# A decoder layer on eight cores: the causal mask taken behind the exponentials and most subtractions of the maximum moved to GpSimd

## The chip, the cores and the metric

The kernel runs on the 8 cores of one Trainium2 chip, with no transfer between cores. The metric is device time in microseconds, that of the slowest core. Each core has TensorE (PE in the profile), VectorE (DVE), ScalarE (ACT), GpSimd (POOL) and SyncE (SP, here used for DMA).

## The reference

One pre-norm decoder layer on x of shape (4, 512, 128):

```
x = x + attn(layernorm(x))            # 16 heads of 8 features
x = x + xattn(ctx, ctx, layernorm(x)) # 77 context rows, one head of 128
x = x + ffn(layernorm(x))             # a layernorm of its own, attn_w, 8 experts by position, gelu

# attn, for each head
R_hat  = (1 + exp(v)) / (1 + exp(v - w * |i - j|))
scores = relu(q @ k.T) * R_hat
scores = where(j > i, -inf, scores)
attn   = softmax(scores / sqrt(8)) @ val        # then @ Wo + bo

# ffn, behind x_attn = xn @ attn_w.T + attn_b + flat
h   = gelu(x_attn @ w1[e] + b1[e]);  eo = h @ w2[e] + b2[e]
out = gelu(eo @ next_w.T + next_b)
```

The attention is over all 512 rows of a batch element.

## The kernel before

**Tiling.** A pair of cores takes one batch element. Each core has two own tiles of 128 query rows, A and B, and the four 128-row key tiles in "slots" in its own order. Heads are worked four at a time (r = 0 to 3, on 32-row groups of TensorE). There are 8 units: units 0 to 3 ("ax" units) cover query tile A with two key tiles, X and A; units 4 to 7 ("B" units) cover query tile B with three key tiles. Of the key tiles in a unit the last is the diagonal one. Unit 7 is `LAST` and is written out by hand, head by head.

**One unit passes through these steps.**
- `scores(u)` (PE, L1014): q times k into PSUM banks 0 to 3. From unit 1 on it waits until all of unit u-1's scores have been weighted (`gated`), as it overwrites them.
- `gates(u)` (DVE, L697; `last_gate` L734 for unit 7): a TENSOR_TENSOR_REDUCE for each head (and, in ax units, for each key tile) multiplies by the weight R_hat, writes to `zbuf` and leaves the running maximum in `m_ax` or `m_b`. The profile calls it CUSTOM_DVE_ANT_0, with a DVE_READ_ACCUMULATOR2 behind it. B units start from the maximum over X in `m_xb`, which `x_tops` (ACT, L500) copies from `m_ax`, scaled by a flag, once units 0 to 3 are gated.
- `shifts(u)` (DVE, L753; `last_shift` L746): relu, and the maximum subtracted, in place in `zbuf`: two SCALAR_TENSOR_TENSOR of 128x512 in an ax unit, four TENSOR_SCALAR of 128x384 (one a head) in a B unit.
- `turn_unit(u, k)` (PE, L1038; `turn_last` L1062): four transposes into PSUM bank 4 or 5. On the diagonal tile a bf16 product of the identity and `causal_b` (0 or -1e30), accumulated in the same bank (L1057, L1071), masks the scores ahead of the exponential.
- `prob(u, k)` (ACT, L507; `last_prob` L516): the exponential, PSUM to `probT` in SBUF.
- `values(u)` (PE, L1101): `probT` times the values, with a ones column for the sum, one unit late; then `o_copy`, `turn_context` and `ctx_save` bring the result to `ctx_ax` or `ctx_b`.

**The order of work** is written out by hand on each engine, with semaphores; each engine runs its list in order. PE's loop body for unit u (L1227 to L1250) is `scores(u + 1)`, `values(u - 1)`, `turn_unit(u, 0)`, `turn_unit(u, 1)`, `turn_context(u - 1)`, in a B unit `turn_unit(u, 2)`, and then a small product of the cross-attention. ACT's (L594 to L619) is

```
o_copy(u - 1); stages of tile A marked "early"; x_tops() at u == G - 1
prob(u, 0); factors("ax") at u == G; prob(u, 1); ctx_save(u - 1); prob(u, 2) in a B unit
```

ACT's first Exp table load ends just ahead of the first exponential. DVE's loop is `gates(u)`, a "mid" stage, `shifts(u)`.

**GpSimd's list** (L289 to L408): constants, two reciprocal roots, `mask_gate(0..3)` (an affine select on the weights), `mask_q(1..3)`, `res_bo` (residual plus bias, for both tiles), `awT_s`, `merge_ax` (L360: how far each maximum lies below the common one), stage `context` of tile A (L383: the two parts of the attention of tile A scaled and added, after unit 5's shifts), `merge_b`, and in the tail the reciprocal roots of four layer norms, `attn_rstd` (128x1) and `xout_rstd` (128x2, L400: one root for each of two norms), in the order attn A, xout A, attn B, xout B.

**The tail** (PE L1252 to L1287, DVE L893 to L926): for each tile output projection, cross-attention (`xscore`, `xmax`, `xprob`, `xprob_turn`, `xprob_copy`, `xout`), `xout_add`, stats, `fnorm` and `flat` (the two normalised copies), `fnorm_turn`, `xattn`, `xattn_copy`, then `up`, `hidden` (gelu), `next`, `act` (gelu), `y`. The biases of the last product come as `out_b` (L994 to L1001: b2 times next_w, plus next_b by a second product) and are added by `next_bias` (L1190). `keep_warm` (L933) issues products that nobody reads.

**DMA.** SP issues all loads in a row at the start; the weights' strips are written to and read back from DRAM. The change moves no DMA.

## Time and profile before

| | us |
|---|---|
| median of three runs | 62.1 (62.08 to 62.39) |
| the profiled execution's own time | 62.61 |
| its span, slowest core (core 0) | 60.6 |
| spans of cores 0 to 7 | 60.6, 59.7, 60.2, 59.1, 60.2, 59.0, 60.3, 59.1 |
| mean granted TensorE clock, each core | 1.000 |
| busy: PE / DVE / ACT / POOL | 51.7 / 40.5 / 36.5 / 17.1 |

The span runs from the first to the last instruction of a core; the profiled execution's own time is 2.0 us longer. Even cores (0, 2, 4, 6) and odd cores hold different query tiles. Times in the rows below count from the span's start.

### The profile page before, as it was taken

What the parts mean: (1) busy time and instruction counts of PE and PEld (TensorE: products, weight loads), DVE (VectorE), ACT (ScalarE), POOL (GpSimd) and SP (SyncE); (2) the same over time, 40 slices, a digit from 0 to 9 for tenths busy, and PEclk for the clock granted to TensorE, in tenths of its full rate; (3) what the DMA queues carried; (4) which work ended last, traced back from release to release, by engine and by line L of the source; (5) the groups of instructions that cost most, each with busy time, mean ns of one, the idle gap of its engine ahead of it and who ended that gap; (6) DMA issues with size and microseconds to landing.
All of it is one profiled execution on the core that took longest, in us unless ns stands there. A gap on an engine that the chain in (4) does not pass through costs nothing.

```text
span 60.6 us, 1513 instructions; the slowest of 8 cores (59.0 to 60.6 us)
## 1 busy us (share of the span) xinstructions
PE 51.7 (85%) x527; PEld 40.7 (67%) x527; DVE 40.5 (67%) x183; ACT 36.5 (60%) x97; POOL 17.1 (28%) x40
## 2 busy tenths in 40 slices
PE   0899798959999997693999999999999798996920
PEld 0899595949978781562655648788589647995910
DVE  0047915599999995089999999994837846544010
ACT  0813999899999382381283663766941676731710
POOL 5807522399267028200010800023000800300000
PEclk9999999999999999999999999999999999999999
DMA  0696601568795599787995000000000000000101
GB/s 0 179 209 164 226 1 36 22 126 92 134 141 53 92 283 263 121 119 128 258 370 235 19 0 11 0 0 0 0 0 0 0 5 0 11 0 0 43 0 43
DMA packets 6347, 5.13 MB, mean 85 GB/s; under 512 B 450, under 2 KB 5954, under 8 KB 6340
## 3 DMA queue, kind: packets, MB, share of 16 engines
q1 hardware_dynamic: 6052, 4.83, 37.3%
q10 hardware_dynamic: 288, 0.21, 1.1%
q8 instruction: 4, 0.07, 0.5%
q14 instruction: 3, 0.02, 0.1%
HBM read 4.85 MB, written 0.19 MB: 83 GB/s over the span
## 4 chain that ended last, share of the span: by engine, by line
PE 65%; DVE 12%; DMA 7%; issue 5%; ACT 4%; POOL 1%; ACTq 1%; DVEq 0%
PE bank L1053 11%; DMA small<-in_small 7%; PE bank L1034 6%; PE bank L1029 5%; PE bank L1114 4%; PE bank L1120 4%; DVE zbuf L728 4%; PE bank L1204 4%; PE bank L1187 3%; DVE zbuf L716 3%; PE bank L1069 3%; PE bank L936 3%; PE bank L1009 2%; PE bank L1057 2%; ACT probT L513 2%
## 5 line engine op out<-in xcount | busy, mean ns | idle before, releaser
L513 ACT ACTIVATE probT<-bank 128x512 f32<-128x512 f32 x17 | 9.9, 594 | 2.0 <-PE bank L1057 1.0
L1053 PE MATMUL bank<-ident,zbuf 128*128 128x128 f32 x68 | 9.5, 279 | 0.3
L936 PE MATMUL bank<-ident 128*128 128x128 f32 x36 | 7.7, 376 | 1.7 <-POOL ident L295 1.7
L1053 PEld LDWEIGHTS bank<-ident,zbuf 128*128 128x128 f32 x68 | 7.4, 141 | 2.1 <-issue 1.1
L728 DVE CUSTOM_DVE_ANT_0 zbuf<-bank,gate,m_xb 128x384 f32<-128x384 f32 x12 | 6.7, 613 | 2.3 <-ACT m_xb L503 2.3
L936 PEld LDWEIGHTS bank<-ident 128*128 128x128 f32 x36 | 6.9, 283 | 1.8 <-POOL ident L295 1.7
L528 ACT COPY o_sb<-bank 128x256 f32<-128x256 f32 (+1 forms) x7 | 2.3, 325 | 7.7 <-PE bank L1114 5.3
L716 DVE CUSTOM_DVE_ANT_0 zbuf<-bank,gate 128x128 f32<-128x128 f32 x28 | 6.2, 283 | 0.7 <-PE bank L1029 0.7
L430 ACT ACTIVATE gate<-range_ax,neg_v,small 128x256 f32<-128x256 f32 x12 | 6.3, 597 | 0.0
L760 DVE SCALAR_TENSOR_TENSOR zbuf<-zbuf,m_ax 128x512 f32<-128x512 f32 x8 | 5.2, 692 | 0.1
L417 ACT ACT_TABLE_LOAD x3 | 3.8, 1283 | 1.7 <-PEq L1349 1.7
L1034 PE MATMUL bank<-kT,q_m 32*128 32x384 f32 x32 | 3.7, 533 | 1.0 <-DVE m_b L728 1.0
L765 DVE TENSOR_SCALAR zbuf<-zbuf,m_b 128x384 f32<-128x384 f32 x12 | 4.2, 415 | 0.1
L400 POOL TENSOR_TENSOR t_rstd<-t_rstd,mhalf 128x2 f32<-128x2 f32 x2 | 1.4, 700 | 9.2 <-DVE t_rstd L800 9.2
L1029 PE MATMUL bank<-kT,q_m 32*128 32x128 f32 x64 | 2.9, 294 | 0.8 <-DVE m_ax L716 0.7
L1114 PE MATMUL bank<-probT,v_all 128*9 128x128 f32 x64 | 2.7, 274 | 0.9 <-issue 0.9
L567 ACT ACTIVATE hid<-bank,side 128x128 f32<-128x128 f32 x8 | 2.3, 368 | 1.7 <-PE bank L1187 1.7
L340 POOL TENSOR_SCALAR q_m<-q_all,mask_c 128x384 f32<-128x384 f32 x3 | 2.7, 905 | 2.0 <-ACT q_all L453 2.0
L1029 PEld LDWEIGHTS bank<-kT,q_m 32*128 32x128 f32 x64 | 2.2, 185 | 1.5 <-issue 1.3
L1114 PEld LDWEIGHTS bank<-probT,v_all 128*9 128x9 f32 x64 | 1.3, 89 | 2.6 <-issue 2.3
L657 DVE BATCH_NORM_STATS2 stats<-res 128x6 f32<-128x128 f32 x4 | 0.9, 276 | 2.9 <-DMA res<-in_rows 2.9
L1187 PE MATMUL bank<-xat,w 128*128 128x128 f32 x16 | 2.2, 279 | 0.6 <-issue 0.6
(187 smaller groups left out, 114.2 us busy)
## 6 DMA issues: line engine op xcount, KB each, us to landing
gate<-strip_scratch SPq DMA_DIRECT2D x8, 256.0 KB, 10.9
gate_near<-strip_scratch SPq DMA_DIRECT2D x1, 512.0 KB, 7.4
w2T<-in_w2T SPq DMA_DIRECT2D x1, 512.0 KB, 8.8
w<-in_w SPq DMA_DIRECT2D x1, 512.0 KB, 8.9
side<-in_side SPq DMA_DIRECT2D x1, 448.0 KB, 5.7
wproj<-in_proj SPq DMA_DIRECT2D x1, 192.0 KB, 4.1
side<-in_side SPq DMA_DIRECT2D x1, 174.0 KB, 5.1
res<-in_rows ACTq DMA_DIRECT2D x1, 128.0 KB, 3.3
```

The source lines that it names most:

```text
L430: nc.scalar.activation(gate[:, u, r, 0:2 * P], range_ax[:, :], ACT.Sigmoid, bias=neg_v[:, g:g + 1], scale=small[:, SM_W + g:SM_W + g + 1]) ...
L513: nc.scalar.activation(probT[:, u % 2, k * 512:(k + 1) * 512], bank_of_turn(n), ACT.Exp).then_inc(exped, 1)
L716: last = dve.tensor_tensor_reduce(zbuf[:, u % ZBUFS, z:z + P], bank[:, r, k * P:(k + 1) * P], weight[:, ::-1], 1.0, 0.0, ALU.mult, ALU.max ...
L728: last = dve.tensor_tensor_reduce(zbuf[:, u % ZBUFS, r * 3 * P:(r + 1) * 3 * P], bank[:, r, 0:3 * P], gate[:, i, r, P:4 * P][:, ::-1], 1.0 ...
L760: dve.scalar_tensor_tensor(out=z, in0=z, scalar=0.0, in1=top, op0=ALU.max, op1=ALU.subtract).then_inc(shifted, 1)
L765: dve.tensor_scalar(z, z, 0.0, m_b[:, r, u - G:u - G + 1], ALU.max, ALU.subtract).then_inc(shifted, 1)
L936: mm(bank[:, b, 0:P], ident[:, :], ident[:, :], start=True, stop=True)
L1029: last = mm(bank[:, r, k * P:(k + 1) * P], q_m[rows_of[r], i, k * P:(k + 1) * P], kT[rows_of[r], k * P:(k + 1) * P], start=True, stop=True)
L1034: last = mm(bank[:, r, 0:3 * P], q_m[rows_of[r], i, 2 * P:3 * P], kT[rows_of[r], P:4 * P], start=True, stop=True)
L1053: last = mm(bank_of_turn(n)[:, r * P:(r + 1) * P], zbuf[:, u % ZBUFS, at:at + P], ident[:, :], start=(r == 0), stop=(r == R - 1 and not di ...
L1114: last = mm(bank[32 * r:32 * r + VW, O_BANK, k * P:(k + 1) * P], v_all[:, slot, G * r + i, :], probT[:, u % 2, k * 512 + r * P:k * 512 + ( ...
L1187: mm(bank[:, UP_BANK[t][c], 0:P], w1[:, t * FF + c * P:t * FF + (c + 1) * P], xat[:, t, :], start=True, stop=True).then_inc(done["up"][t], 1)
```

## The change

- **Mask.** `turn_unit` no longer adds `causal_b`. Instead GpSimd clears the masked part of `probT` behind the exponential: `mask_prob(u)`, an affine select of 128x512 in place, for units 0 to 6, and `mask_last_prob(r)`, 128x128, for heads 0 and 1 of unit 7 (heads 2 and 3 keep the product). `values` waits for it ahead of its last key tile.
- **Subtractions.** GpSimd takes the X half of units 2 and 3 (`shift_x`: four TENSOR_SCALAR of 128x128) and heads 0 to 2 of each B unit (`shift_head`: TENSOR_SCALAR of 128x384), unit 7's too. DVE keeps the rest. In B units each head's maximum has a semaphore count of its own (`head_gated`).
- **`x_tops`** is issued ahead of `o_copy(2)` on ACT instead of behind it.
- **Stage `context`** of tile A goes from GpSimd to DVE, behind unit 5's shift; DVE folds the flag into a SCALAR_TENSOR_TENSOR.
- **DVE's list for unit 7** is four gates and one shift, where gates and four shifts alternated.
- **`xout_rstd`** is split into two roots of 128x1: the one that `fnorm` needs first, the one that `flat` needs later, and tile A's second one behind `attn_rstd` of tile B.
- **Biases.** next_b is added by DVE as it copies `out_b` out of PSUM (a second product falls away); that addition goes ahead of `flat` of tile A. `next_bias(0)` takes the place of one `keep_warm(3, 1)`, `next_bias(1)` stays behind `w2n_products(1)`; `xattn_copy(1)` goes ahead of `y(0)`. One bank of `up` changes with it.

```diff
+    POOL_AX = (2, 3)
+    POOL_HEADS = 3
+    def vector_shifts(u):
+        return sum(2 - (v in POOL_AX) if is_ax(v) else R - POOL_HEADS for v in range(u))
+    def pool_shifts(u):
+        return sum(int(v in POOL_AX) if is_ax(v) else POOL_HEADS for v in range(u))
+    MASKED_LATE = 2
...
-        A_AT = {"context": (5, "early"), "context_sum": (6, "mid"), "context_turn": (6, "early"),
+        A_AT = {"context": (5, "late"), "context_sum": (6, "mid"), "context_turn": (6, "early"),
...
-        UP_BANK = ((1, 2, 0, TAIL_BANK), (1, 2, TAIL_BANK, 4))
+        UP_BANK = ((1, 2, 4, TAIL_BANK), (1, 2, TAIL_BANK, 4))
...
+            def shift_x(u):
+                pool.wait_ge(x_gated, POOL_AX.index(u) + 1)
+                for r in range(R):
+                    z = zbuf[:, u % ZBUFS, r * P:(r + 1) * P]
+                    last = pool.tensor_scalar(z, z, 0.0, m_ax[:, 0, r, u:u + 1], ALU.max, ALU.subtract)
+                last.then_inc(pool_shifted, 1)
+            def shift_head(u, r):
+                if u == LAST:
+                    pool.wait_ge(last_gated, r + 1)
+                else:
+                    pool.wait_ge(head_gated, R * (u - G) + r + 1)
+                z = zbuf[:, u % ZBUFS, r * 3 * P:(r + 1) * 3 * P]
+                pool.tensor_scalar(z, z, 0.0, m_b[:, r, u - G:u - G + 1], ALU.max, ALU.subtract
+                                   ).then_inc(pool_shifted, 1)
+            def mask_prob(u):
+                k = turns_of(u) - 1
+                pool.wait_ge(exped, first_turn(u) + k + 1)
+                own = probT[:, u % 2, k * 512:(k + 1) * 512].rearrange("p (r n) -> p r n", n=P)
+                pool.affine_select(out=own, in_=own, compare_op=ALU.is_ge, fill=0.0, base=0,
+                                   pattern=[[0, R], [1, P]], channel_multiplier=-1).then_inc(prob_masked, 1)
+            def mask_last_prob(r):
+                pool.wait_ge(exped, first_turn(LAST) + r + 1)
...
             mask_gate(2)
+            mask_prob(0)
+            shift_x(2)
             mask_gate(3)
+            mask_prob(1)
...
-            pool.tensor_scalar(awT_s[:, :], mat["awT"], col["ln_scale"], 1.0, ALU.mult, ALU.mult
-                               ).then_inc(aw_scaled, 1)
+            shift_x(3)
+            mask_prob(2)
...
             merge_ax()
-            stage("context", 0)
+            for u in range(G, UNITS):
+                for r in range(POOL_HEADS):
+                    shift_head(u, r)
+                mask_prob(u - 1)
+                if u == G:
+                    pool.tensor_scalar(awT_s[:, :], mat["awT"], col["ln_scale"], 1.0, ALU.mult, ALU.mult
+                                       ).then_inc(aw_scaled, 1)
             merge_b()
+            for r in range(MASKED_LATE):
+                mask_last_prob(r)
             stage("attn_rstd", 0)
-            stage("xout_rstd", 0)
+            xout_rstd(0, 1)
             stage("attn_rstd", 1)
-            stage("xout_rstd", 1)
+            xout_rstd(0, 0)
+            xout_rstd(1, 1)
+            xout_rstd(1, 0)
...
             for u in range(LAST):
+                if u == G - 1:
+                    x_tops()
                 if u >= 1:
                     o_copy(u - 1)
                 for name in a_tail(u, "early"):
                     stage(name, 0)
-                if u == G - 1:
-                    x_tops()
...
-            last_gate(0)
-            last_gate(1)
-            last_shift(0)
-            last_gate(2)
-            last_shift(1)
-            last_gate(3)
-            last_shift(2)
-            last_shift(3)
+                for name in a_tail(u, "late"):
+                    stage(name, 0)
+            for r in range(R):
+                last_gate(r)
+            last_shift(R - 1)
...
             stage("fnorm", 0)
+            stage("xmax", 1)
+            dve.wait_ge(ld_row, 16)
+            dve.wait_ge(out_b_psum, 1)
+            dve.tensor_tensor(out_b[:, :], bank[0:2, 2, 0:D], next_b, ALU.add).then_inc(out_b_ready, 1)
             stage("flat", 0)
-            stage("xmax", 1)
             stage("xattn_copy", 0)
             stage("xrec", 1)
             stage("xprob_copy", 1)
-            dve.wait_ge(out_b_psum, 1)
-            dve.tensor_copy(out_b[:, :], bank[0:2, 2, 0:D]).then_inc(out_b_ready, 1)
...
-                diagonal = k == turns_of(u) - 1
-                if is_ax(u):
-                    pe.wait_ge(shifted, shifts_before(u) + k + 1)
+                if u in POOL_AX and k == 0:
+                    pe.wait_ge(pool_shifted, pool_shifts(u) + 1)
+                elif is_ax(u):
+                    pe.wait_ge(shifted, vector_shifts(u) + (1 if u in POOL_AX else k + 1))
...
-                if diagonal:
-                    pe.wait_ge(causal_ready, 2)
-                    last = mm(bank_of_turn(n).rearrange("p (r n) -> p r n", n=P), ident_b[:, :],
-                              causal_b[:, :].rearrange("p (o n) -> p o n", o=1).to_broadcast([P, R, P]),
-                              start=False, stop=True)
...
                     for k, slot in enumerate((SLOT_X, SLOT_A)):
+                        if k == 1:
+                            pe.wait_ge(prob_masked, u + 1)
...
                     for k in range(3):
                         pe.wait_ge(exped, first_turn(u) + k + 1)
+                        if k == 2:
+                            pe.wait_ge(prob_masked, u + 1)
...
             stage("xattn", 0)
-            out_b_bias()
             stage("xprob_turn", 1)
-            keep_warm(3, 1)
+            next_bias(0)
             stage("xout", 1)
             up(0, (0, 1, 2, 3))
             w2n_products(1, (0, 1, 2, 3))
-            next_bias(0)
             next_bias(1)
```

## Rows read from the trace of the kernel before

**Rows 1.** The page's head and busy times

```profile
span 60.6 us, 1513 instructions; the slowest of 8 cores (59.0 to 60.6 us)
PE 51.7 (85%) x527; PEld 40.7 (67%) x527; DVE 40.5 (67%) x183; ACT 36.5 (60%) x97; POOL 17.1 (28%) x40
```

**Rows 2.** The chain that ended last, core 0: start us, us, what

```profile
23.83 0.92 issue
...
25.92 0.62 DVE zbuf L728
...
28.22 0.93 PE bank L1034 x8
29.14 0.56 PE bank L1114 x16
...
31.63 0.22 PE bank L1057
31.85 0.89 PE bank L1034 x8
...
35.66 0.86 PE bank L1034 x8
...
40.40 0.33 PE bank L1069 x3
...
53.01 0.64 PE bank L1197 x4
```

**Rows 3.** Waits, core 0: who waited for whom: total us, times, longest us

```profile
DVE zbuf L728 <- ACT m_xb L503: 2.3, 1, 2.3
...
PE bank L1034 <- DVE m_b L728: 1.0, 1, 1.0
...
DVE ctx_all L829 <- PE bank L1098: 0.9, 1, 0.9
```

**Rows 4.** GpSimd's groups by shape, core 0: xcount | busy us, mean ns | idle before

```profile
L332 POOL TENSOR_SCALAR_AFFINE_SELECT gate<-gate 128x512 f32<-128x512 f32 x3 | 1.9, 639 | 2.0 <-ACT gate L430 1.9
...
L354 POOL TENSOR_TENSOR res_bo<-res,side 128x128 f32<-128x128 f32 x2 | 0.9, 454 | 0.0
...
L355 POOL TENSOR_SCALAR awT_s<-side 128x128 f32<-128x128 f32 x1 | 0.4, 369 | 0.0
...
L310 POOL TENSOR_SCALAR_AFFINE_SELECT causal_f<-causal_f 128x128 f32<-128x128 f32 x1 | 0.3, 284 | 0.0
```

**Rows 5.** The three instructions of L340 on GpSimd, core 0: duration ns min/median/max

```profile
L340 POOL TENSOR_SCALAR q_m<-q_all,mask_c x3: 588/591/1537, 11.5 to 13.4; 128x384 f32<-128x384 f32 x3
```

**Rows 6.** Two groups of DVE by shape, core 0

```profile
L760 DVE SCALAR_TENSOR_TENSOR zbuf<-zbuf,m_ax 128x512 f32<-128x512 f32 x8 | 5.2, 692 | 0.1
L765 DVE TENSOR_SCALAR zbuf<-zbuf,m_b 128x384 f32<-128x384 f32 x12 | 4.2, 415 | 0.1
```

**Rows 7.** Timeline of core 1, GpSimd and then DVE: start us, us

```profile
15.78 0.64 POOL L332 TENSOR_SCALAR_AFFINE_SELECT gate<-gate_near 128x512 f32<-128x512 f32 x1 [0.73 <-DMA gate_near<-strip_scratch]
16.38 1.75 POOL L354 TENSOR_TENSOR res_bo<-res,side 128x128 f32<-128x128 f32 x2
...
15.82 2.01 DVE L760 SCALAR_TENSOR_TENSOR zbuf<-zbuf,m_ax 128x512 f32<-128x512 f32 x2
```

**Rows 8.** Timeline of core 0 in units 1 to 3

```profile
16.27 1.29 DVE L760 SCALAR_TENSOR_TENSOR zbuf<-zbuf,m_ax 128x512 f32<-128x512 f32 x2
...
23.73 0.22 POOL L365 TENSOR_TENSOR below_m<-below_m,m_ax 128x16 f32<-128x16 f32 x1
...
24.31 0.28 POOL L367 TENSOR_SCALAR below<-below_m 128x16 f32<-128x16 f32 x1
```

**Rows 9.** Timeline of core 0, unit 7 and the tail

```profile
41.51 0.58 POOL L396 TENSOR_TENSOR t_rstd<-t_rstd,mhalf 128x1 f32<-128x1 f32 x1 [1.13 <-DVE t_rstd L800]
...
42.12 0.49 ACT L520 ACTIVATE probT<-bank 128x384 f32<-128x384 f32 x1 [0.24 <-PE bank L1071]
...
47.19 0.70 POOL L400 TENSOR_TENSOR t_rstd<-t_rstd,mhalf 128x2 f32<-128x2 f32 x1 [5.10 <-DVE t_rstd L800]
```

More of the change, by code:

```diff
@@ L143, in decoder_program @@
         tile_sel = row_sb[:, 0:2 * P]
-        next_b, xattn_b = (row_sb[0:1, (2 + k) * P:(3 + k) * P] for k in range(2))
+        next_b, xattn_b = row_sb[:, 2 * P:3 * P], row_sb[0:1, 3 * P:4 * P]
         w1 = sb("w1", [P, 2 * FF])
@@ L341, in mask_q @@
                                    ).then_inc(q_masked, 1)
+            def shift_x(u):
[20 more added lines that the diff above has]
+                pool.wait_ge(exped, first_turn(LAST) + r + 1)
+                own = probT[:, LAST % 2, (r * 3 + 2) * P:(r * 3 + 3) * P]
+                pool.affine_select(out=own, in_=own, compare_op=ALU.is_ge, fill=0.0, base=0,
+                                   pattern=[[1, P]], channel_multiplier=-1).then_inc(prob_masked, 1)
             mask_gate(0)
@@ L756, in shifts @@
                     dve.wait_ge(gated, u + 1)
-                    for k in range(2):
+                    for k in range(1 if u in POOL_AX else 0, 2):
                         z = zbuf[:, u % ZBUFS, k * 512:(k + 1) * 512].rearrange("p (r n) -> p r n", n=P)
@@ L816, in stage @@
             def stage(name, t):
-                if name == "context_sum" and t == 0:
+                if name == "context":
+                    dve.wait_ge(factor_ax, 1)
+                    dve.wait_ge(ctx_saved, G)
+                    whole = "p r g w -> p (r g) w"
+                    by_x, by_a = (factor[:, k, :].rearrange("p (h o) -> p h o", o=1).to_broadcast([P, H, VW])
+                                  for k in range(2))
+                    dve.tensor_tensor(part_a[:, :, :, :].rearrange(whole), ctx_ax[:, 1, :, :, :].rearrange(whole), by_a,
+                                      ALU.mult)
+                    link(dve.scalar_tensor_tensor(
+                        out=part_x[:, 0, :, :, :].rearrange(whole), in0=ctx_ax[:, 0, :, :, :].rearrange(whole),
+                        scalar=flag_a, in1=by_x, op0=ALU.mult, op1=ALU.mult))
+                    dve.tensor_tensor(ctx_all[:, 0, :, :, :].rearrange("p r g w -> p (r g w)"),
+                                      part_a[:, :, :, :].rearrange("p r g w -> p (r g w)"),
+                                      part_x[:, 0, :, :, :].rearrange("p r g w -> p (r g w)"), ALU.add
+                                      ).then_inc(done[name][t], 1)
+                elif name == "context_sum" and t == 0:
                     dve.wait_ge(done["context"][t], 1)
@@ L923, in _ @@
             stage("fnorm_copy", 1)
+            stage("xattn_copy", 1)
             stage("y", 0)
-            stage("xattn_copy", 1)
             stage("y", 1)
@@ L1065, in turn_last @@
                 pe.wait_ge(exped, n - 1)
-                pe.wait_ge(shifted, shifts_before(LAST) + r + 1)
+                await_head(LAST, r)
+                late = r < MASKED_LATE
                 for k in range(3):
                     at = r * 3 * P + k * P
-                    mm(bank_of_turn(n)[:, k * P:(k + 1) * P], zbuf[:, LAST % ZBUFS, at:at + P], ident[:, :],
-                       start=(k == 0), stop=False, is_transpose=True)
-                mm(bank_of_turn(n)[:, 2 * P:3 * P], ident_b[:, :], causal_b[:, :], start=False, stop=True
-                   ).then_inc(turned, 1)
+                    last = mm(bank_of_turn(n)[:, k * P:(k + 1) * P], zbuf[:, LAST % ZBUFS, at:at + P], ident[:, :],
+                              start=(k == 0), stop=(late and k == 2), is_transpose=True)
+                if not late:
+                    pe.wait_ge(causal_ready, 2)
+                    last = mm(bank_of_turn(n)[:, 2 * P:3 * P], ident_b[:, :], causal_b[:, :], start=False, stop=True)
+                last.then_inc(turned, 1)
             def first_values():
@@ L1184, in up @@
                         pe.wait_ge(out_b_ready, 1)
+                    if t == 0 and c == 2:
+                        pe.wait_ge(done["xprob_copy"][1], 1)
                     if t == 1 and c < FC - 1:
```

64 lines of the change are left out of this document (30 added, 34 removed).

## The prediction

> **What bounds the kernel now.** I read the busy times first: PE is busy for 51.7 of 60.6 us, DVE for 40.5, GpSimd for only 17.1 [rows 1]. Then the chain of waits in order of time. From unit 4 on PE's loop body can be followed by its scores product (L1034), which opens each: the bodies of units 4, 5 and 6 start at 28.22, 31.85 and 35.66, and unit 7's first transpose is at 40.40 [rows 2]. So a B unit takes 3.6 to 3.8 us of PE in a row, and whatever shortens or delays PE's list there moves the end one for one. The one hole in the chain is at the change from unit 3 to unit 4. PE stands 0.92 us with nothing to wait for ("issue"), in the middle of the value products of unit 2 [rows 2]; ACT's copy behind them is late, the copy of X's maxima behind that copy is late too, DVE waits 2.3 us for it and starts unit 4's gates at 25.92 [rows 2, 3]; PE then waits 1.0 us for those gates, until 28.22 [rows 2, 3]. The change strikes at this hole and at DVE's load, and pays with GpSimd's time.
>
> **X's maxima ahead.** Without the wait DVE could start unit 4 up to 2.3 us sooner, but only 1.0 us of that reaches PE [rows 3]; then PE's own list binds. So this part is worth 1.0 us at most. DVE's other relief (in a B unit one subtraction instead of four, and a subtraction pitch below the 0.415 us of its row [rows 6]) is worth nothing beyond that by itself, since PE binds in the B units already.
>
> **The mask off PE.** The product that masks (L1057) took 0.22 us of the chain in a unit [rows 2]; it falls away in seven units. In units 4 to 6, where PE binds, that is 3 x 0.22 = 0.7 us. In units 0 to 3 it is lost in the waits that follow. In unit 7 two small products go, under 0.1 us together.
>
> **GpSimd's price, step by step.** Each new piece has a row near it: the affine select of 128x512 took 0.64 us, a TENSOR_SCALAR of 128x128 0.37 [rows 4], one of 128x384 0.59 [rows 5]. max and subtract in place of two multiplications I cost the same; the bounds are 0.59 below, as no row of this shape is shorter, and above the 1.54 that one of the three took [rows 5]. That one ran beside two subtractions of DVE. The other way round on core 1, DVE's two subtractions took 2.01 us instead of 1.29 where a mask_gate had begun 0.04 us earlier, and the two res_bo behind it took 1.75 us instead of 0.9 [rows 7, 8, 4]. So these two engines exclude each other there, and each meeting costs the one that comes second the rest of the other's instruction. The gates seem exempt: two of L340's three stayed at 0.59 [rows 5].
>
> The Trainium skill, SBUF — State Buffer, section "SBUF: two separate sides", says why: the two share one pair of ports, held as an exclusive lock for the whole of an instruction, against VectorE operations in a two-port mode or with two SBUF inputs. The traces agree for the two-input subtraction. By that page a float32 TENSOR_SCALAR of DVE locks as well, which no row here isolates; by the rule the sum below stands as it is, and if only two-input operations locked, it would be 0.4 us more gain.
>
> Now GpSimd's list from unit 1 on, core 0. The mask of unit 0 can't start while DVE's pair is on, so at 17.6 [rows 8]. Then: mask 0.64; about 0.2 for unit 2's gates (an estimate); four subtractions 1.5, and 0.65 behind DVE's remaining half (half of 1.29 [rows 8]): 20.5. mask_gate(3) 0.64, mask 0.64, res_bo 0.9: 22.7. Unit 3's X half 1.5 + 0.65, mask 0.64: 25.5. merge_ax 1.2 (first step about 0.3, then 23.73 to 24.59 [rows 8]): 26.7. Three heads of unit 4, 1.8, and 0.4 behind DVE's own TENSOR_SCALAR, if that one excludes GpSimd as the two-input one does (0 if not) [rows 5, 6]: 28.9. Mask of unit 3: 29.5. A GpSimd instruction starts 0.03 to 0.04 before its forerunner's end (16.38 against 15.78 + 0.64 [rows 7]), some 0.5 in all, so about 29.0. It has no hole in this list: GpSimd binds here. PE needs this mask ahead of the second half of unit 3's values, 0.3 us long, and so ends them at about 29.4, where before they ended at 29.14 + 0.56 = 29.70 [rows 2]. Of the 1.0 us just 0.3 is left. The "issue" hole of 0.92 falls into the time in which PE would wait for unit 2's mask anyway.
>
> **Units 4 to 7.** A B unit asks GpSimd for 3 x 0.59 + 0.64 + 0.4 = 2.8 us, below PE's 3.4 to 3.6, so it catches up. From the end of an exponential to the usable mask is 0.7 us; PE has the next scores (0.89 [rows 2]) and two thirds of the values to do meanwhile, and ACT needs 0.6 for the exponential, so this is even, and I charge 0.1 us in all. DVE's new stage `context`, three operations with two inputs, holds unit 6's gates for some 0.5 us; DVE has that spare now that it does one subtraction of four: nothing. If GpSimd were late here, the price would be its lateness in full. At unit 7's first transpose PE is therefore 0.3 + 0.7 - 0.1 = 0.9 us ahead, 39.5.
>
> **Unit 7 and the tail.** The root of tile A's first norm started at 41.51, 1.1 us behind the first transpose [rows 9, 2]. Now it stands on GpSimd behind the mask of head 1, which waits for that head's exponential (42.12 + 0.49 = 42.6, 2.2 behind) and takes 0.28 [rows 9, 4]. So it starts 1.3 to 1.4 us later in relation. DVE, which waits for it, was idle for 0.9 us a little later [rows 3]; 0.3 of the rest I charge as loss, what ACT and PE hide being 0.1. Gains in the tail: of two bias products in the chain (0.64 us [rows 2]) one moves into a wait of PE, 0.3; the root of 128x1 takes 0.58 against 0.70 for 128x2 [rows 9] and starts one DVE instruction sooner, 0.2. Against them `flat` of tile A now waits for xmax of tile B, the out_b addition and a root behind that of tile B: 0.35 later. Net gain 0.15.
>
> **Sum.** 0.9 at unit 7's first transpose, up to 0.1 for its two products, - 0.3 for the root, + 0.15 in the tail: 0.8 us (0.85 with all of the 0.1). The profiled execution of 62.61 us (span 60.6) would be 61.8, with span 59.8; the median of 62.1 would be 61.3, which I forecast. At GpSimd's lower bound the list no longer binds (rival 1); at its upper one, 1.54 a head, unit 4 alone would be 2.9 us later, so the time is slower than before (rival 3 starts far below that).
>
> **Rivals.**
> 1. GpSimd keeps up (the lock seldom bites, as DVE's list shifts out of its way). For it: GpSimd is at 28% [rows 1] and only two kinds of DVE instruction are in its way. Against: the list above has no hole. Then PE has the whole 1.0 us: 62.1 - 1.5 = 60.6 us.
> 2. Everything given back: the "issue" hole, which I let vanish behind a mask wait, lands outside it (0.92 us [rows 2]), or the list ends 0.8 us later. 62.1 us, no change within 0.5%. For it: the hole has no releaser, so nothing ties it to its place.
> 3. Slower: GpSimd's B unit becomes the longest. Place: the wait of the values for the mask, once a unit. It decides from 3h + 0.64 + 0.4 above 3.6 on, h being one head's subtraction, so from h = 0.85 us. With h = 0.9 unit 4 is 0.9 us later and each of three units 0.2: 61.3 + 0.9 + 0.6 = 62.8 us. For it: h was 1.54 once [rows 5], and DVE's work in B units now meets GpSimd's all the time. Against: two of three at 0.59 beside gates, and gates fill most of DVE's time. The Trainium skill, Perfetto Trace Analysis, section "Optimizing Scalar/DVE Operations", warns that moving work between these two might not help, as they share an SBUF port.
>
> That the change doesn't do what it says I give nothing: the masks and subtractions are plainly on another engine.
>
> **Chances.** Forecast (60.9 to 61.8) 0.46; rival 1 0.25; rival 2 0.13; rival 3 0.16. A measurement of this kernel tells about 0.5% (0.3 us) from no change. Faster takes the forecast and rival 1: 0.71. Same is rival 2 less its edges: 0.12. Slower is rival 3 and a bit of rival 2: 0.17. The range reaches from rival 1 with 0.3 more of gain, 60.3, to rival 3 just short of its priced point, 62.7.
>
> **What would show it.** Right: DVE's wait for m_xb gone; GpSimd near 30 us busy, without idle time from 17.6 to 29; PE's value products of units 2 and 3 waiting for probT by an affine select; the scores product that opens unit 5's body near 31.3 instead of 31.85, unit 7's first transpose near 39.5; attn_rstd waiting for the mask, not for DVE; head subtractions of 0.6 us, and some of 0.9 to 1.0 beside DVE's. Wrong: GpSimd idle between 22 and 28 us (rival 1), an issue hole behind 29 (rival 2), head subtractions of a mean above 0.85 us (rival 3).

## The result, and the profile after

The changed kernel took 73.91 us (median of 4 runs, 73.39 to 75.37) against 62.25 for the kernel before, measured beside it: a ratio of 1.186, 95% interval 1.176 to 1.196. The forecast was 61.3 us, with a range to 62.7. It missed by 12.6 us and on the wrong side. In some executions the cores of one die run at a lower clock than the others and the time is some per cent longer: the times here are medians of all executions, the ratios and intervals leave those slow ones out, so the two need not divide out.

The page of the profile after (core 5, the slowest; the execution took 73.39 us) shows where. Below are its head, the busy times, two lines of the 40 slices and three groups of GpSimd instructions (busy us, mean ns | idle before).

```profile
span 71.7 us, 1511 instructions; the slowest of 8 cores (69.2 to 71.7 us)
...
PE 54.7 (76%) x514; PEld 42.9 (60%) x514; DVE 37.7 (53%) x172; ACT 36.9 (51%) x97; POOL 45.3 (63%) x67
...
POOL 6555207945899999999999999999340350410000
PEclk9999999999999559998579999999999999559998
...
L371 POOL TENSOR_SCALAR zbuf<-zbuf,m_b 128x384 f32<-128x384 f32 x12 | 19.0, 1596 | 0.0
...
L361 POOL TENSOR_SCALAR zbuf<-zbuf,m_ax 128x128 f32<-128x128 f32 x8 | 6.6, 829 | 0.5 <-DVE m_ax L761 0.5
...
L379 POOL TENSOR_SCALAR_AFFINE_SELECT probT<-probT 128x512 f32<-128x512 f32 x7 | 4.7, 678 | 1.6 <-ACT probT L558 1.6
```

Against [rows 1], GpSimd went from 17.1 to 45.3 us busy. It has no free slice from a quarter to seven tenths of the span, and the twelve head subtractions show no idle time ahead of them. One of these takes 1.60 us, where the forecast had 0.59; an X quarter takes 0.83 where it had 0.37. The affine select is as forecast, 0.68 for 0.64. PE's clock, full throughout before, falls to half three times on this core.

The same can be followed on core 0, whose rows stand ahead of the prediction. First GpSimd's timeline (start us, length us, engine line operation tile, xcount):

```profile
22.88 3.22 POOL L361 TENSOR_SCALAR zbuf<-zbuf,m_ax 128x128 f32<-128x128 f32 x4
26.06 0.63 POOL L379 TENSOR_SCALAR_AFFINE_SELECT probT<-probT 128x512 f32<-128x512 f32 x1
...
27.84 4.76 POOL L371 TENSOR_SCALAR zbuf<-zbuf,m_b 128x384 f32<-128x384 f32 x3
32.56 0.64 POOL L379 TENSOR_SCALAR_AFFINE_SELECT probT<-probT 128x512 f32<-128x512 f32 x1
33.20 0.45 POOL L443 TENSOR_SCALAR awT_s<-side 128x128 f32<-128x128 f32 x1
33.63 4.73 POOL L371 TENSOR_SCALAR zbuf<-zbuf,m_b 128x384 f32<-128x384 f32 x3
38.33 0.63 POOL L379 TENSOR_SCALAR_AFFINE_SELECT probT<-probT 128x512 f32<-128x512 f32 x1
```

Then PE's timeline of the same core (in brackets: idle time ahead of it, and what ended it):

```profile
33.26 0.62 PE L1183 MATMUL bank<-probT,v_all 128*9 128x128 f32 x8 [2.76 <-POOL probT L379]
33.80 1.97 PE L1120 MATMUL bank<-ident,zbuf 128*128 128x128 f32 x8
...
39.10 0.41 PE L1191 MATMUL bank<-probT,v_all 128*9 128x128 f32 x8 [0.75 <-POOL probT L379]
39.44 1.09 PE L1120 MATMUL bank<-ident,zbuf 128*128 128x128 f32 x8
...
44.46 0.41 PE L1191 MATMUL bank<-probT,v_all 128*9 128x128 f32 x8 [1.60 <-POOL probT L379]
...
47.59 0.49 PE L1132 MATMUL bank<-ident,zbuf 128*128 128x128 f32 x3
...
49.69 0.41 PE L1191 MATMUL bank<-probT,v_all 128*9 128x128 f32 x8 [1.05 <-POOL probT L379]
```

The reader is to see two lists in lock-step. GpSimd needs 4.73 + 0.63 = 5.36 us for a B unit, and PE's values behind the mask start 5.84, 5.36 and 5.23 us after one another (33.26, 39.10, 44.46, 49.69; the first of these holds the 0.45 us of `awT_s` too). PE's bodies were 3.6 to 3.8 us long before [rows 2].

From DVE's first gate (11.39 us on core 0 before, 10.41 after) to the copy of the last result the way grew by 9.6 us, from 46.98 to 56.58. Up to the end of unit 3's values it grew by 5.2 (29.70 - 11.39 = 18.3; 33.26 + 0.62 - 10.41 = 23.5), from there to unit 7's first transpose by 3.2 (47.59 - 10.41 = 37.2 against 40.23 - 11.39 = 28.8, less those 5.2), and behind it by 1.3, most of which is the wait of 49.69. The slowest core grew by 11.1 us (71.7 against 60.6). It has one more fall of the clock, in the tail: from its product of `flat` (58.91) to its last xattn (66.86) it took 7.95 us, where core 1, whose clock held there, took 6.20 (58.86 to 65.06).

### The profile page after: what moved, and what is told of

It reads as the page before. It is cut to its first block and busy times, and to the rows that moved or that the text cites. A ratio compares the mean times of both kernels' runs of the same rounds, so it can differ in the third digit from the quotient of the medians.

```text
span 71.7 us, 1511 instructions; the slowest of 8 cores (69.2 to 71.7 us)
## 1 busy us (share of the span) xinstructions
PE 54.7 (76%) x514; PEld 42.9 (60%) x514; DVE 37.7 (53%) x172; ACT 36.9 (51%) x97; POOL 45.3 (63%) x67
## 5 line engine op out<-in xcount | busy, mean ns | idle before, releaser
L371 POOL TENSOR_SCALAR zbuf<-zbuf,m_b 128x384 f32<-128x384 f32 x12 | 19.0, 1596 | 0.0
L1120 PE MATMUL bank<-ident,zbuf 128*128 128x128 f32 x68 | 11.3, 314 | 0.3
L1120 PEld LDWEIGHTS bank<-ident,zbuf 128*128 128x128 f32 x68 | 9.0, 162 | 2.0 <-issue 1.3
L997 PE MATMUL bank<-ident 128*128 128x128 f32 x34 | 7.0, 370 | 1.7 <-POOL ident L308 1.7
L1183 PE MATMUL bank<-probT,v_all 128*9 128x128 f32 x64 | 3.3, 290 | 5.3 <-POOL probT L379 5.3
L434 POOL TENSOR_TENSOR t_rstd<-t_rstd,mhalf 128x1 f32<-128x1 f32 x4 | 2.2, 552 | 7.5 <-DVE t_rstd L846 7.5
L361 POOL TENSOR_SCALAR zbuf<-zbuf,m_ax 128x128 f32<-128x128 f32 x8 | 6.6, 829 | 0.5 <-DVE m_ax L761 0.5
L1191 PE MATMUL bank<-probT,v_all 128*9 128x128 f32 x72 | 3.1, 274 | 3.8 <-POOL probT L379 3.8
L379 POOL TENSOR_SCALAR_AFFINE_SELECT probT<-probT 128x512 f32<-128x512 f32 x7 | 4.7, 678 | 1.6 <-ACT probT L558 1.6
L1183 PEld LDWEIGHTS bank<-probT,v_all 128*9 128x9 f32 x64 | 1.0, 89 | 7.6 <-POOL probT L379 6.2
L1191 PEld LDWEIGHTS bank<-probT,v_all 128*9 128x9 f32 x72 | 1.5, 89 | 5.8 <-issue 5.8
L806 DVE SCALAR_TENSOR_TENSOR zbuf<-zbuf,m_ax 128x512 f32<-128x512 f32 x6 | 4.3, 742 | 0.1
```

Source lines behind the costliest of these rows:

```text
L361: last = pool.tensor_scalar(z, z, 0.0, m_ax[:, 0, r, u:u + 1], ALU.max, ALU.subtract)
L371: pool.tensor_scalar(z, z, 0.0, m_b[:, r, u - G:u - G + 1], ALU.max, ALU.subtract).then_inc(pool_shifted, 1)
L379: pool.affine_select(out=own, in_=own, compare_op=ALU.is_ge, fill=0.0, base=0, pattern=[[0, R], [1, P]], channel_multiplier=-1).then_inc(p ...
L806: dve.scalar_tensor_tensor(out=z, in0=z, scalar=0.0, in1=top, op0=ALU.max, op1=ALU.subtract).then_inc(shifted, 1)
L997: mm(bank[:, b, 0:P], ident[:, :], ident[:, :], start=True, stop=True)
L1120: last = mm(bank_of_turn(n)[:, r * P:(r + 1) * P], zbuf[:, u % ZBUFS, at:at + P], ident[:, :], start=(r == 0), stop=(r == R - 1), is_trans ...
```

## The experiments

The ratios are to the kernel before, timed on the same chip in the same rounds, with their 95% intervals. Kernels that shared a chip: e1 to e4; e5 to e8; e9 to e12. Between these groups only the ratios can be set side by side, and with less certainty than within one.

**e1: which form of TENSOR_SCALAR costs what.** The kernel before, with 16 more GpSimd steps (and a copy ahead of them) behind its last stage, where DVE has little to do. They work on scratch tiles of their own, and the kernel takes 77.83 us with them.

```diff
+            mb = mask_c[:, 1:2]
+            link(pool.tensor_copy(bz[:, :], res[:, 0:3, :].rearrange('p q d -> p (q d)')))
+            link(pool.tensor_scalar(bz[:, :], bz[:, :], mb, 1.0, ALU.mult, ALU.mult))
+            link(pool.tensor_scalar(bz[:, :], bz[:, :], 0.0, mb, ALU.max, ALU.subtract))
+            link(pool.tensor_scalar(bz[:, :], bz[:, :], mb, 0.0, ALU.subtract, ALU.max))
+            link(pool.tensor_scalar(bz[:, :], bz[:, :], 0.0, mb, ALU.max, ALU.mult))
+            link(pool.tensor_scalar(bz[:, :], bz[:, :], 1.0, mb, ALU.mult, ALU.subtract))
+            link(pool.tensor_scalar(bz[:, :], bz[:, :], 1.0, mb, ALU.mult, ALU.mult))
+            link(pool.tensor_scalar(bz[:, :], bz[:, :], 0.0, 0.5, ALU.max, ALU.subtract))
...
```

> The kernel before with 16 extra GpSimd subtractions and scalings on a scratch tile, issued behind its last GpSimd stage, each waiting for the one ahead. Theory (the form is slow: GpSimd takes some 4 times as long per element for max with 0.0 and then a subtraction of a pointer operand as for two multiplications): the max/subtract step takes 1.5 to 1.6 us at 128x384 and 0.7 at 128x128 although DVE is nearly idle then, the mult/mult step 0.59 and 0.37. Rival (the shared port with DVE stretches them): both take 0.6 here, with DVE idle. The others tell which part is slow: the operation max, the operation subtract, or the constant ahead of the pointer.

GpSimd's timeline, core 0 (the lines of the kernel follow the order above, from L416 on max and subtract; L424 is add and mult, L425 subtract and mult, L426 max and mult, L427 is mult and mult on 128x128, L428 max and subtract on 128x128):

```profile
54.03 1.57 POOL L416 TENSOR_SCALAR bz<-bz,mask_c 128x384 f32<-128x384 f32 x1
55.70 1.58 POOL L417 TENSOR_SCALAR bz<-bz,mask_c 128x384 f32<-128x384 f32 x1
57.38 1.58 POOL L418 TENSOR_SCALAR bz<-bz,mask_c 128x384 f32<-128x384 f32 x1
59.07 1.58 POOL L419 TENSOR_SCALAR bz<-bz,mask_c 128x384 f32<-128x384 f32 x1
60.75 0.59 POOL L420 TENSOR_SCALAR bz<-bz,mask_c 128x384 f32<-128x384 f32 x1
61.42 1.50 POOL L421 TENSOR_SCALAR bz<-bz 128x384 f32<-128x384 f32 x1
...
66.30 0.58 POOL L424 TENSOR_SCALAR bz<-bz,mask_c 128x384 f32<-128x384 f32 x1
66.99 1.58 POOL L425 TENSOR_SCALAR bz<-bz,mask_c 128x384 f32<-128x384 f32 x1
68.66 1.57 POOL L426 TENSOR_SCALAR bz<-bz,mask_c 128x384 f32<-128x384 f32 x1
...
70.32 0.38 POOL L427 TENSOR_SCALAR bz<-bz,mask_c 128x128 f32<-128x128 f32 x1
70.81 0.72 POOL L428 TENSOR_SCALAR bz<-bz,mask_c 128x128 f32<-128x128 f32 x1
```

Same tile, same shape, same type: two multiplications take 0.59 us (0.69 the first time, at 53.24, while DVE still wrote `flat`), an addition and a multiplication 0.58, and every form that holds a max or a subtraction 1.50 to 1.58. It is not the pointer (0.5 in its place still takes 1.50), nor the order, nor the writing in place (out of place it took 1.57), nor DVE, which had four instructions between 54 and 60 us and none behind that. A column costs (1572 - 719) / 256 = 3.3 ns with max and subtract and (587 - 375) / 256 = 0.83 ns with two multiplications. With the quick forms the trace agrees with the Trainium skill, GPSIMD Engine Reference, section "Elementwise — side-by-side cycle accounting", where up to two operations per element cost 1.03 cycles at 1.2 GHz, an estimate of 0.86 ns a column; for max and subtract that figure is too low by a factor of nearly four here, and the measurement decides.

**e2: all subtractions back on DVE**, in the order of before, the rest of the change kept.

```diff
-    POOL_AX = (2, 3)
-    POOL_HEADS = 3
+    POOL_AX = ()
+    POOL_HEADS = 0
...
-            shift_x(2)
...
-            shift_x(3)
...
-            for r in range(R):
-                last_gate(r)
-            last_shift(R - 1)
+            last_gate(0)
+            last_gate(1)
+            last_shift(0)
...
```

> The changed kernel with every subtraction back on DVE, in the order of the kernel before in unit 7; masks, copy of the maxima ahead, context on DVE and the tail as changed. Theory (GpSimd's subtractions are the whole loss): 60.3 to 61.5 us, so faster than before. Rival (the masks behind the exponentials, or the lost warm-up products and a slower TensorE clock, cost by themselves): above 63 us.

63.86 us against 63.35: 1.011 [1.001, 1.021]. The expected 60.3 to 61.5 us missed, and the rival named there (a clock that falls) is part of it, as e8 shows. So nearly all of the loss is in the subtractions' move, but what is left does not gain either. On core 0 the way from the first gate to unit 7's first transpose is 28.32 us, 0.5 shorter than before, but 0.3 longer than on the cores of before that had no hole (28.06 on cores 3, 5 and 7): PE waits 1.05 us for unit 6's gates, behind `context`. In the tail a core can lose that again and more. Core 2, the slowest here, in windows of 1 us (the columns: window and its length, busy share of PE, its weight load, DVE, ACT and GpSimd with instructions, granted clock, DMA share and GB/s):

```profile
48.00:49.00 1.00, 0.26 (x2) 0.19 (x2) 0.70 (x4) 0.76 (x4) 0.19 (x1) 1.00 0.03 8
...
50.00:51.00 1.00, 0.82 (x5) 0.78 (x5) 0.27 (x2) 0.26 (x2) 0.00 (x0) 0.72 0.00 0
51.00:52.00 1.00, 1.00 (x7) 1.00 (x6) 0.90 (x5) 0.62 (x2) 0.00 (x0) 0.50 0.05 16
```

and PE's timeline there:

```profile
48.84 0.46 PE L1245 MATMUL bank<-ident,flat 128*128 128x128 f32 x2 [0.74 <-DVE flat L930]
...
50.65 1.92 PE L1265 MATMUL bank<-xat,w 128*128 128x128 f32 x8
```

PE waits 0.74 us for `flat` of tile A, which the change put behind xmax, the addition of `out_b` and a second root; behind it, in the window from 50 us on, the granted clock falls from 1.00 to 0.50, that is from 2.4 to 1.2 GHz, and the next eight products take 1.92 us. The wait alone does not decide it: in this execution all eight cores had the 0.74 us, and the other seven kept the full clock behind it (the eight products in 1.06 us).

**e3: only the X halves back on DVE**, the three heads of each B unit stay on GpSimd (`POOL_AX = ()`, both `shift_x` calls out).

> The changed kernel with the X halves of units 2 and 3 back on DVE and the heads of the B units still on GpSimd. Theory (GpSimd's list is the bound from unit 2 to unit 7, every instruction on it counts): some 6.5 us of GpSimd's 45 fall away, ahead of unit 4, and the time falls by 4 to 6 us to 68 to 70. Rival (the X halves are hidden, only the B units bind): 73 to 74 us.

70.80 and 72.51 us against 63.35, with no interval: only the 70.80 counts for a ratio, a little above the expected 68 to 70. The heads' mean was 1584 ns. Of the 10 us between the changed kernel and e2, then, the larger part, some 7 us (70.80 less e2's 63.86), is the heads'.

**e4: X's maxima ahead, and nothing else.** The kernel before with one thing moved:

```diff
             for u in range(LAST):
+                if u == G - 1:
+                    x_tops()
                 if u >= 1:
                     o_copy(u - 1)
                 for name in a_tail(u, "early"):
                     stage(name, 0)
-                if u == G - 1:
-                    x_tops()
```

> The kernel before with the copy of X's maxima alone moved ahead of o_copy(2). The prediction's step: DVE starts unit 4's gates 2.0 to 2.3 us sooner, PE gains 1.0 us, the time is 61.0 to 61.3 us. Rival (the gates then wait for something else, or PE's issue hole of 0.92 us grows): within 0.3 us of before.

62.23 us against 63.35, 0.974 [0.965, 0.983]: faster than both kernels. PE's timeline, core 0, the scores that open the bodies of units 3 and 4:

```profile
21.80 0.93 PE L1034 MATMUL bank<-kT,q_m 32*128 32x384 f32 x8
...
25.23 0.93 PE L1034 MATMUL bank<-kT,q_m 32*128 32x384 f32 x8
```

The step from unit 3's to unit 4's is 3.43 us where it was 5.66 (28.22 - 22.56) before: the wait of 1.0 us for the gates and the "issue" hole of 0.92 [rows 2, 3] are both gone on this core. Which of the two the moved call took away, the other cores tell. Before, the hole stood on cores 0, 2, 4 and 6 (0.92 to 1.19 us) and on no odd core. Core 1 before:

```profile
22.72 0.93 PE L1034 MATMUL bank<-kT,q_m 32*128 32x384 f32 x8
...
27.28 0.93 PE L1034 MATMUL bank<-kT,q_m 32*128 32x384 f32 x8 [1.03 <-DVE m_b L728]
```

That step is 4.56 us with the wait and without a hole; in e4 it is 3.43 on all six cores without a hole. So the moved call is worth 1.1 us. The hole is a matter of its own: in this execution of e4 it stands on core 6 (1.46 us) and core 1 (0.37). It comes on some cores and not on others, but at one place of PE's list, in the value products of unit 2. Core 0 before and core 2 of e2:

```profile
23.42 0.41 PE L1114 MATMUL bank<-probT,v_all 128*9 128x128 f32 x8
24.74 0.41 PE L1114 MATMUL bank<-probT,v_all 128*9 128x128 f32 x8 [0.92 <-issue]
```

```profile
23.55 0.60 PE L1186 MATMUL bank<-probT,v_all 128*9 128x128 f32 x11
24.65 0.40 PE L1186 MATMUL bank<-probT,v_all 128*9 128x128 f32 x5 [0.49 <-issue]
```

Before and in e4 it stands behind the eighth of the 16 products, in e2 behind the eleventh, three products later, and three mask products have fallen away ahead of it there.

**e5: the quick form in the place of the slow one.** The changed kernel, in which GpSimd's subtractions are two multiplications; the relu and the subtraction of the maximum are left out of GpSimd's parts, and all waits stay.

```diff
-                    last = pool.tensor_scalar(z, z, 0.0, m_ax[:, 0, r, u:u + 1], ALU.max, ALU.subtract)
+                    last = pool.tensor_scalar(z, z, mhalf[:, 0:1], 0.001, ALU.mult, ALU.mult)
...
-                pool.tensor_scalar(z, z, 0.0, m_b[:, r, u - G:u - G + 1], ALU.max, ALU.subtract
+                pool.tensor_scalar(z, z, mhalf[:, 0:1], 0.001, ALU.mult, ALU.mult
```

> The changed kernel with GpSimd's 20 subtractions in the form that was quick in the run of the forms: two multiplications, by -0.5 and by 0.001, same tiles, same order, same waits. It leaves out the relu and the maximum in the heads that GpSimd takes. Theory (the form of the instruction is the whole error, the prediction's list of GpSimd's work was otherwise right): a head takes 0.6 us, 0.75 to 0.9 where it meets DVE, and the time is 0.98 to 1.02 of before (0.987 by the prediction's sum, more where the tail costs). Rival (the lock with DVE or the number of steps on GpSimd binds even then): above 1.05 of before.

62.94 against 62.52, 1.005 [0.999, 1.010]. That one swap takes the ratio from 1.186 to 1.005. Every execution had cores with a mean granted clock of 0.966 to 0.972; in the profiled one these are the three of eight cores (0, 2 and 7) on which the clock fell behind the wait for `flat`, as in e2. GpSimd's timeline, core 0:

```profile
28.70 1.71 POOL L371 TENSOR_SCALAR zbuf<-zbuf,mhalf 128x384 f32<-128x384 f32 x3
31.32 0.64 POOL L379 TENSOR_SCALAR_AFFINE_SELECT probT<-probT 128x512 f32<-128x512 f32 x1 [0.91 <-ACT probT L558]
```

Three heads take 1.71 us in place of 4.73, and GpSimd now waits for ACT: it is the one that is ahead.

**e6, e7: the parts that do not touch the subtractions, added to e4.** e7 is e4 and the masks on GpSimd; e6 is e7 and the stage `context` on DVE:

```diff
-        A_AT = {"context": (5, "early"), "context_sum": (6, "mid"), "context_turn": (6, "early"),
+        A_AT = {"context": (5, "late"), "context_sum": (6, "mid"), "context_turn": (6, "early"),
...
-            stage("context", 0)
...
+                for name in a_tail(u, "late"):
+                    stage(name, 0)
```

> The kernel before with the maxima copied ahead and the masks behind the exponentials on GpSimd; nothing else. By the prediction each B unit is 0.22 us shorter on PE less waits of 0.1 in all: 0.3 to 0.6 us below the copy alone (which was 0.974 of before), so 0.965 to 0.97. Rival (DVE with its four subtractions binds the B units as soon as PE is relieved, and PE waits for masks in units 1 to 3): 0.97 to 0.98, no gain over the copy alone. With context on DVE (e6) it would be 0.5 to 1.0 us slower than this, as DVE is the bound there.

> The kernel before with three parts of the change: maxima copied ahead, masks behind the exponentials on GpSimd, stage context on DVE. All subtractions on DVE, the tail as before. Beside e2 it lacks only the tail's edits. Theory (the tail's edits open a hole of some 1 us in PE's work ahead of flat, and TensorE's clock then falls to half on some cores): 0.97 to 0.985 of before and granted clocks near 1.00, against 1.011 for e2. Rival (the tail is neutral): 1.00 to 1.015.

e7: 61.31 against 62.52, 0.982 [0.977, 0.987]. e6: 62.26, 0.997 [0.994, 1.000]. Both missed what was expected (0.965 to 0.97, and 0.97 to 0.985). The intervals of e4 and e7 overlap, so the masks gain nothing that shows; `context` on DVE costs 1.5 points. In e7 DVE's timeline of core 0 shows where the 0.22 us of PE per unit went (the accumulator reads are left out):

```profile
27.67 0.60 DVE L754 CUSTOM_DVE_ANT_0 zbuf<-bank,gate,m_xb 128x384 f32<-128x384 f32 x1
...
29.93 1.81 DVE L791 TENSOR_SCALAR zbuf<-zbuf,m_b 128x384 f32<-128x384 f32 x4
31.66 0.60 DVE L754 CUSTOM_DVE_ANT_0 zbuf<-bank,gate,m_xb 128x384 f32<-128x384 f32 x1
```

and GpSimd's of the same stretch:

```profile
30.38 0.79 POOL L350 TENSOR_SCALAR_AFFINE_SELECT probT<-probT 128x512 f32<-128x512 f32 x1 [3.83 <-ACT probT L539]
```

DVE has no gap: four gates and four subtractions follow one another, 3.99 us a unit here (27.67 to 31.66). PE waits 0.27 to 0.32 us for `m_b` ahead of each body. So with the masks off PE, DVE binds. In the kernel before it was as full; DVE, core 0:

```profile
29.52 0.61 DVE L728 CUSTOM_DVE_ANT_0 zbuf<-bank,gate,m_xb 128x384 f32<-128x384 f32 x1
...
31.79 1.41 DVE L765 TENSOR_SCALAR zbuf<-zbuf,m_b 128x384 f32<-128x384 f32 x4
33.12 0.61 DVE L728 CUSTOM_DVE_ANT_0 zbuf<-bank,gate,m_xb 128x384 f32<-128x384 f32 x1
```

One unit's first gate to the next one's took 3.60 us there, the four subtractions 1.41. Beside the affine select they take 1.81, one of them 0.79 instead of 0.41. That is the exclusion of [rows 7, 8], now with a DVE instruction of one float32 input, which no row of before had isolated; by the Trainium skill, SBUF — State Buffer, section "SBUF: two separate sides", a DVE instruction in a two-port mode and a GpSimd instruction shut each other out as with a two-input one, and this trace agrees, as far as one lengthened subtraction a unit can tell. With `context` on DVE as well, PE waits 1.10 us for unit 6's gates (L1066 at 34.02) instead of 0.28.

**e8: the hole in the tail filled.** e2 with four filler products on PE ahead of tile A's xattn:

```diff
             out_b_product()
+            keep_warm(3, 4)
             stage("xattn", 0)
```

> Kernel e2 (all of the change but GpSimd's subtractions) with four warm-up products in the hole that PE has while it waits for flat of tile A. They write a bank that nobody reads then. Theory (the hole itself costs little, the clock that falls behind it does): granted clocks of 1.00, 1 to 2 us less on the slowest core than e2, 0.98 to 0.99 of before. Rival (the clock falls for another reason, or the cores' differences come from elsewhere): 1.00 to 1.015 as e2, clocks of 0.97 on some cores.

62.52 against 62.52, 0.998 [0.995, 1.001]; no core in any of the 12 executions had a mean clock under 0.99. The clocks came as expected, the ratio (0.98 to 0.99) did not. With the clock held, the tail's edits gain nothing: e6, which has the masks, the maxima and `context` but not the tail, has 0.997 on the same chip. Core 1 in the same windows:

```profile
48.00:49.00 1.00, 1.00 (x8) 0.67 (x8) 0.86 (x4) 0.56 (x3) 0.58 (x2) 1.00 0.03 8
...
51.00:52.00 1.00, 1.00 (x11) 1.00 (x11) 0.68 (x3) 0.53 (x3) 0.00 (x0) 1.00 0.00 0
```

**e9: e5 and e8 together**, the quick form (with the same parts left out) and the filler.

> Kernel e5 (quick form on GpSimd, relu and maximum left out there) with the four warm-up products of e8 in PE's hole ahead of flat. With the price of the form and the clock both taken out, what is left is the change as the prediction's sum saw it. If its other terms were right: 0.987 to 0.992 of before (e5 was 1.005, the filling was worth 0.013 in e8 against e2). If the sum missed something else of size: 0.995 or more.

62.25 against 63.40, 0.981 [0.969, 0.992], clocks of 0.993 and above. But for the filler this is the kernel that the forecast had priced, at 61.3 / 62.1 = 0.987.

**e10, e12: e4 and e7 again**, on a third chip.

> The kernel before with the copy of the maxima alone ahead, as in e4, here on one chip with the masks added (e12). 0.970 to 0.980 of before; 1.0 us from the wait for the gates and 0.9 us from PE's issue hole on the cores that lose it.

> Kernel e7 again, beside e10 on one chip: the maxima ahead and the masks behind the exponentials on GpSimd. e7 was 0.982 and e4 0.974 of before on two chips. If the masks on GpSimd are worth the 0.3 to 0.6 us of the prediction: 0.005 to 0.010 below e10. If the waits they bring (0.6 us for unit 0's, DVE as the bound of the B units) take that back or more: equal to e10 or 0.003 to 0.010 above.

e10: 0.983 [0.975, 0.992], above the expected 0.970 to 0.980; six of its eight cores had the hole in the profiled execution, 0.37 to 1.74 us. e12: of six executions (61.45 to 63.61 us, median 62.85) only the one of 61.45 counts for a ratio, beside 61.54 to 62.15 in the four of e10 that do, so there is no interval, and it tells e7 and e4 no better apart.

**e11: as much as GpSimd can carry.** The changed kernel with one head of each B unit on GpSimd, none of X, and the filler (`POOL_AX = ()`, `POOL_HEADS = 1`, unit 7's gates and other three shifts alternating again).

> The changed kernel with one head of each B unit on GpSimd in place of three and no X halves there, and the filling of e8. Its result is that of the reference. GpSimd's B unit is then 1.57 + 0.64 = 2.2 us, 2.6 with a meeting, below PE's 3.6. If lateness of GpSimd's list is what costs (3h + 0.64 + 0.4 above 3.6), it costs nothing here: 0.990 to 1.000 of before, as e8's 0.998 or a little better, as DVE has one subtraction less. Rival (each slow step delays the transposes of its unit however few they are): above 1.01.

61.72 against 63.40, 0.981 [0.976, 0.986], better than the expected 0.990 to 1.000. GpSimd's unit is now 1.57 + 0.75 = 2.3 us, and it waits for DVE's maxima (0.4 to 1.5 us each time). Two heads would ask 2 x 1.57 + 0.64 = 3.8 us of it, above PE's 3.6; that was not run. The whole change, at a third of the load, gains what e4's one moved call gains.

## Why the prediction was wrong, by its steps

**GpSimd's price: the step that failed.** "max and subtract in place of two multiplications I cost the same" took 0.59 us from L340 [rows 5], whose operations are two multiplications. With the operations that the change has, it is 1.57 to 1.60, and for 128x128 0.72 to 0.83 where the forecast had 0.37. e1 shows this by itself. e5 shows that it is the cause of the loss: the same kernel, waits and queues with the quick form gives 1.005 instead of 1.186. The list of GpSimd then closes. From the first gate to the end of unit 3's mask the forecast had 29.0 - 11.4 = 17.6 us; after it was 33.20 - 10.41 = 22.8. X's eight took 6.6 us instead of 4.3, unit 4's heads 4.8 instead of 2.2: 4.9 of the 5.2 us. With these prices the prediction's own sum would have come near (an estimate): 61.3 + 2.3 for X's eight + 2.6 for unit 4's heads + 3 x (5.35 - 3.6) for the other units = 71.5 us, and the slower tail of the slowest core is 1.75 us of the 2.4 that are left to 73.9.

**Rival 3 had the mechanism, not its size.** Its place (the values' wait for the mask, once a unit) and its point of decision (0.85 us a head) are what the trace shows at 1.57. The price it was given was worked out at h = 0.9, and for the upper bound the prediction priced unit 4 alone (2.9 us); 3 x 1.57 + 0.64 = 5.35 us a unit against PE's 3.6 is far outside the range. The upper bound of 1.54 stood in the working, read as a meeting with DVE [rows 5]. It was nearly the right number for a wrong reason: the chance and the range were taken from the nearer row, though the two ends of the bound lay on different sides of the point of decision.

**The rival cause, the shared port, falls.** In e5 the heads ran beside the same gates and took 0.57 to 0.63 us each, and in e1 the slow forms were slow with DVE near idle.

**X's maxima ahead: the wait was sized right, what is left of it was not.** The forecast had 1.0 us at most and 0.3 left behind GpSimd's list. The wait is worth 1.1 us (4.56 to 3.43, cores without a hole), and by itself the moved call gains 1.7 to 2.6% (e10, e4), that is 1.1 to 1.6 us. The 2.0 us on core 0 of e4 (26.87 us from the first gate to unit 7's transpose instead of 28.84) hold the hole of 0.92 us besides, which that core happened not to have. In e9, where GpSimd's list is the quick one, not 0.3 but 0.78 us are left at the end of unit 3's values (28.00 + 0.41 - 10.88 = 17.53 against 18.31).

**The mask off PE: 0.7 expected, nothing seen on the chip's time and a loss on the quiet cores.** From the first gate to unit 7's first transpose the cores of e4 without a hole took 26.7 to 27.4 us, those of e7 27.5 to 27.6. The chip's time, set by its slowest core, does not show this; it fits that the hole stood on 8 of the 16 cores of the profiled executions of e4 and e10 and on 1 of 16 of e7 and e12, but no run shows that the masks thin it out. That PE binds was only half the reading. DVE's list was as long as PE's in the B units before, 3.60 us without a gap, so PE's 0.22 us could count only as far as DVE was relieved, and each select lengthens DVE's subtractions (e7). In e9, where DVE is relieved, the bodies of units 4 and 5 are still 3.68 and 3.87 us (3.59 and 3.78 in e4): the 24 value products of one unit take 1.11 us instead of 0.85 since they wait for the mask. That is 0.26 us a unit, where 0.1 was charged for all.

**`context` on DVE: nothing charged.** Right where DVE has been relieved (in e9 its stage holds unit 6's gates back to 31.76, and PE loses under 0.1 us by it), 1.5 points where it has not (e6).

**The tail.** Where the clock holds, the way from unit 7's first transpose to the last copy is 18.15 us in e9, 18.14 before: the -0.3, +0.1 and +0.15 summed up well, though no run parts them. The first root did start later as forecast: 2.6 us behind the first transpose (41.39 - 38.79), where it was 1.3. What was not foreseen is that `flat`'s wait, for which 0.35 us was charged, is followed by half the clock on some cores: 1.92 us for eight products instead of 1.06, and 1.77 instead of 1.06 for the eight behind them. e2 and e8 give 1.011 and 0.998, e5 and e9 1.005 and 0.981; each pair was timed on two chips, and the intervals of the first just overlap at 1.001, so the clocks show the cause and the size is less sure.

**The sum.** For the kernel without the failed step and with the clock held (e9), the forecast's 0.9 us at unit 7's first transpose was 0.93 (28.84 - 27.91), and its ratio of 0.987 lies in the interval. Much of that is luck. Up to the end of unit 3's values 0.78 us were gained for 0.3, behind it 0.15 for 0.6. And 0.92 us of the 28.84 were the hole, which core 0 had and the odd cores had not: on cores 3, 5 and 7 the same way went from 28.06 to 27.87, by 0.2 us. Of the signs named ahead, DVE's wait for `m_xb` did go and the values did wait for an affine select; "GpSimd near 30 us busy" was 45.3, "head subtractions of 0.6" were 1.6, and the sign of rival 3, a mean above 0.85 us, was there.

**What is faster than both** is the one moved call (e4, e10). e7 and e11 measure the same within their intervals. The moved call itself is worth the 1.1 us of the wait; what the hole adds or takes on a chip changes with the execution, and what causes it stays open.

## What to carry to other kernels

Price an instruction on GpSimd by its operations and not by its shape alone; where no row has the very operations, one run that times the form by itself, behind the kernel's last stage, is cheaper than any argument, above all when the bounds of the price lie on both sides of the point at which the engine would bind. Work that is handed to a helper which runs in lock-step with the bound engine costs its lateness in every round, not once. And before an engine's relief is counted as gain, look for the second engine whose list has no gap either.

## What the runs showed of the hardware

- GpSimd's TENSOR_SCALAR on float32: 0.58 to 0.59 us at 128x384 for mult with mult and add with mult (0.69 once), 1.50 to 1.58 us for each form tried with a max or a subtract in it; 0.38 and 0.72 at 128x128. 3.3 ns a column against 0.83.
- PE's granted clock fell from 1.00 to 0.50 after waits in PE's list, and stayed there for some 3 us. In the changed kernel, core 0, the wait of 2.76 us up to 33.26 stands ahead of this (columns as in e2):

```profile
33.00:34.00 1.00, 0.74 (x9) 0.33 (x10) 0.41 (x1) 0.06 (x1) 1.00 (x3) 0.64 0.00 0
34.00:35.00 1.00, 1.00 (x6) 1.00 (x6) 0.00 (x0) 0.36 (x2) 1.00 (x1) 0.50 0.00 0
35.00:36.00 1.00, 1.00 (x7) 1.00 (x6) 0.00 (x0) 0.86 (x3) 1.00 (x2) 0.50 0.00 0
```

  The eight transposes at 33.80 took 1.97 us, those at 39.44 at full clock 1.09. Such a wait does not always bring the fall: in the tail of e2 one core of eight lost the clock behind 0.74 us, in that of e5 three of eight, and in the changed kernel cores 1 and 7 kept it behind the 1.93 us up to 22.8 and 23.0, behind which core 0 lost it. With four filler products in the tail's wait (e8, e9) no core's mean clock was under 0.99.
- PE's "issue" hole, with nothing in the trace that ends it, stands at one place of PE's list, in the value products of unit 2, on some cores and not on others: 0.37 to 1.74 us behind the eighth product (before, e4, e10), 0.22 to 0.77 behind the eleventh where three products fewer stand ahead (e2, e8, e11, e12). In e5, e6, e7, e9 and the changed kernel no core of the profiled execution had it. A second one, 0.55 to 0.56 us ahead of tile B's xattn, was there on all eight cores of the kernel before.
- DVE and GpSimd in e7: a DVE subtraction of one float32 input (128x384) took 0.79 us instead of 0.41 beside GpSimd's affine select; the gates, whose scores come from PSUM, kept their 0.60.
